# Looking up node rows with bfloat16 one-hots in three bfloat16 parts

### What does this kernel compute?

```python
x = sp(atomic_embedding)
g = f_ij @ Wg.T                                  # 400,000 edges x 64 -> 128
u = sp(x @ Wi.T + bi)
msg = sp(x[idx_j] @ Wj.T + bj) * g               # idx_j = dst, sorted
u = u + jax.ops.segment_sum(msg, idx_i, ...)     # idx_i = src, in no order
```

### What was edited?

The window is no longer kept in float32. It is split into three bfloat16 parts (the value rounded, what is left of it rounded, and what is left then), whose sum stands for the float32 row. The one-hot is written as bfloat16, and each lookup of a tile is three bfloat16 matmuls that add up in PSUM, instead of one in float32. The split of the next chunk's window is made during the chunk before: two copies by ScalarE (in groups 1 and 3) and two subtractions by VectorE (in groups 2 and 4), in turns. At the chunk's end ScalarE copies the three parts (128 x 384 bfloat16) where it copied the window (128 x 128 float32). The load buffer is given free by the first subtraction. For the first chunk all four steps of the split stand ahead of VectorE's first one-hots.

```diff
-            window = sb("p2_window", [P, P])
+            window_split = sb("p2_window_split", [P, 3, P], BF16)
+            window_rest = sb("p2_window_rest", [P, P])
+            window = sb("p2_window", [P, 3, P], BF16)
             wbase = sb("p2_wbase", [P, 1])
-            hot = sb("p2_hot", [P, 2, GE])
+            hot = sb("p2_hot", [P, 2, GE], BF16)
...
                         for k in range(GT):
                             col = slice(k * P, (k + 1) * P)
-                            m = pe.matmul(values_ps[:, col], hot[:, g % 2, col], window[:, :], start=True, stop=True)
+                            for n in range(3):
+                                m = pe.matmul(values_ps[:, col], hot[:, g % 2, col], window[:, n, :],
+                                              start=n == 0, stop=n == 2)
                         m.then_inc(looked_up, 1)
...
+                    def window_rests(c):
+                        dve.wait_ge(window_high, c + 1)
+                        if not isinstance(c, int) or c:
+                            dve.wait_ge(window_low, c)
+                        dve.tensor_tensor(window_rest[:, :], window_in[:, :], window_split[:, 0, :], ALU.subtract
+                                          ).then_inc(window_taken, 1)
+
+                    def window_lows(c):
+                        dve.wait_ge(window_mid, c + 1)
+                        dve.tensor_tensor(window_split[:, 2, :], window_rest[:, :], window_split[:, 1, :], ALU.subtract
+                                          ).then_inc(window_low, 1)
+
                     dve.wait_ge(split_made, 2)
+                    window_rests(0)
+                    window_lows(0)
                     bucket_hots(0, 0)
...
                             if nxt:
                                 place_rows(*nxt)
+                            if after is not None and g == 2:
+                                window_rests(c + 1)
+                            if after is not None and g == 4:
+                                window_lows(c + 1)
...
+                    def split_high(c):
+                        act.wait_ge(window_in_made, c * 16 + 16)
+                        if not isinstance(c, int) or c:
+                            act.wait_ge(window_set, c)
+                        act.copy(window_split[:, 0, :], window_in[:, :]).then_inc(window_high, 1)
+
+                    def split_mid(c):
+                        act.wait_ge(window_taken, c + 2)
+                        act.copy(window_split[:, 1, :], window_rest[:, :]).then_inc(window_mid, 1)
+
                     def set_window(c):
-                        act.wait_ge(window_in_made, c * 16 + 16)
+                        act.wait_ge(window_low, c + 1)
 
                         act.wait_ge(looked_up, c * CG + 2)
-                        act.copy(window[:, :], window_in[:, :]).then_inc(window_set, 1)
-                        act.wait_ge(window_set, c + 1)
-                        act.sem_inc(window_taken, 1)
+                        act.copy(window[:, :, :], window_split[:, :, :]).then_inc(window_set, 1)
...
                             if nxt:
                                 keep_ranks(*nxt, closes(*nxt))
+                            if after is not None and g == 1:
+                                split_high(c + 1)
+                            if after is not None and g == 3:
+                                split_mid(c + 1)
```

More of the change, by code:

```diff
@@ L1759, in gnn_kernel @@
                                                         sem("p2_window_set"))
+            window_high, window_mid, window_low = sem("p2_window_high"), sem("p2_window_mid"), sem("p2_window_low")
             sync_passed, scatters_passed = sem("p2_sync_passed"), sem("p2_scatters_passed")
@@ L2150, in keep_ranks @@
                             act.copy(ranks[:, :], rank_ps[:, GT - 1, :]).then_inc(ranks_kept, 1)
+                    split_high(0)
+                    split_mid(0)
                     set_window(0)
```

### What does the profiler show before the change?

One profiled execution on the slowest core, in us unless ns is written; L12 is line 12 of the kernel. 1 busy time (PEld: TensorE's weight loads), 2 busy tenths in 40 slices (PEclk: granted clock), 3 DMA queues, 4 the chain that ended last, 5 costly groups with the idle time before them and its releaser, 6 DMA issues. The chain is left out here.

```text
span 7485.3 us, 158870 instructions
## 1 busy us (share of the span) xinstructions
PE 6583.2 (88%) x41510; PEld 4782.8 (64%) x41510; DVE 5325.9 (71%) x21484; ACT 2404.5 (32%) x4535; POOL 4796.2 (64%) x4858
## 2 busy tenths in 40 slices
PE   5299999999999669999999999999999999998765
PEld 4166666666666446666777777777777777777633
DVE  7588888888888765555667766776766666766687
ACT  0255555555555432222111111111111121110154
POOL 0277777777777227777777777777777777774000
PEclk9599999999999766666889988998999988988887
DMA  1544444444444432222455545554555545555511
GB/s 43 157 120 134 118 134 130 122 134 121 132 134 120 141 115 82 81 81 81 140 143 147 144 136 143 145 145 133 148 145 145 146 136 144 146 143 176 182 55 37
DMA packets 557885, 947.63 MB, mean 127 GB/s; under 512 B 152829, under 2 KB 351738, under 8 KB 556954
## 3 DMA queue, kind: packets, MB, share of 16 engines
q1 hardware_dynamic: 378298, 575.82, 28.5%
q0 software_dynamic: 179296, 369.11, 16.1%
HBM read 577.94 MB, written 359.99 MB: 125 GB/s over the span
## 5 line engine op out<-in xcount | busy, mean ns | idle before, releaser
L1890 POOL DMA_INDIRECT sorted_rows<-p_out,p_sidx x3128 | 3115.8, 996 | 977.9 <-issue 938.5
L1146 POOL DMA_INDIRECT wgot<-y_parts,widx x1650 | 1599.0, 969 | 651.3 <-issue 515.5
L1228 PE MATMUL wdense_ps<-yb,wcounts 128*128 128x384 bf16 x8036 | 1652.0, 326 | 0.9 <-issue 0.9
L1373 ACT CAST wcounts<-wcounts_ps 128x686 bf16<-128x686 f32 x1476 | 1246.7, 845 | 897.1 <-PE wcounts_ps L1182 877.9
L1942 PE MATMUL p_back_ps<-p_back_hot,p_back 128*128 128x128 f32 x8000 | 1092.7, 295 | 35.3 <-DVE p_back_hot L2052 34.3
L2017 DVE TENSOR_SCALAR p_hot<-p_ends_ps,p_wbase 128x512 f32<-128x512 f32 x782 | 585.1, 748 | 751.3 <-PE p_ends_ps L1918 721.9
L1228 PEld LDWEIGHTS wdense_ps<-yb,wcounts 128*128 128x128 bf16 x8036 | 786.2, 98 | 458.3 <-issue 2.0
L1942 PEld LDWEIGHTS p_back_ps<-p_back_hot,p_back 128*128 128x128 f32 x8000 | 1003.2, 204 | 98.8 <-DVE p_back_hot L2052 44.3
L1926 PE MATMUL p_filt_ps<-p_wg,p_attr 64*128 64x128 f32 x6256 | 1058.6, 318 | 1.3 <-DMA p_attr<-in_attr_t 1.3
L1926 PEld LDWEIGHTS p_filt_ps<-p_wg,p_attr 64*128 64x128 f32 x6256 | 890.2, 216 | 200.5 <-issue 197.5
L1935 PE MATMUL p_values_ps<-p_window,p_hot 128*128 128x128 f32 x6256 | 1013.9, 313 | 0.0
(11 more groups left out here) (236 smaller groups left out, 6218.1 us busy)
## 6 DMA issues: line engine op xcount, KB each, us to landing
p_back<-sorted_rows SPq DMA_DIRECT2D x500, 516.0 KB
p_attr<-in_attr_t SPq DMA_DIRECT2D x782, 128.0 KB
sorted_rows<-zeros SPq DMA_DIRECT2D x39, 2515.5 KB
sorted_rows<-p_out,p_sidx POOLq DMA_INDIRECT x3128
wgot<-y_parts,widx POOLq DMA_INDIRECT x1650
p_rows<-rows_tab SPq DMA_DIRECT2D x782, 2.0 KB
y_parts<-yb SPq DMA_DIRECT2D x7, 1344.0 KB, 6.6
p_window_in<-v_tab SPq DMA_DIRECT2D x131, 64.0 KB
```

The costliest lines, as they stand in the source:

```text
L1146: pool.indirect_dma_start(out=got[:, par, t, :], out_offset=None, in_=y_parts, in_offset=bass.IndirectOffsetOnAxis(ap=idx[:, par, t:t + 1] ...
L1228: m = pe.matmul(sums_ps[:, par, 0:3 * P], counts[:, at, :], yb[:, at, :, :].rearrange("p n f -> p (n f)"), start=at == 0, stop=at == 2 * Y ...
L1373: act.copy(counts[:, half * YH:(half + 1) * YH, 2 * j * SPAN:(2 * j + 2) * SPAN].rearrange("p b (t d) -> p t b d", d=SPAN), counts_ps[:, b ...
L1890: pool.indirect_dma_start(out=sorted_rows, out_offset=bass.IndirectOffsetOnAxis(ap=sidx[:, g, k:k + 1], axis=0), in_=rows[:, g, k, :], in_ ...
```

### How fast was the old version?

| what | before |
|---|---|
| median of 3 runs | 7476.4 us |
| the profiled execution's own time | 7487.09 us |
| span of its profile | 7485.3 us |
| PE busy | 6583.2 us (88%) |
| PEld busy | 4782.8 us (64%) |
| DVE busy | 5325.9 us (71%) |
| ACT busy | 2404.5 us (32%) |
| POOL busy | 4796.2 us (64%) |
| message stage, first lookup to start of the last scatter | 2757.7 to 6833.6 us |
| PE's granted clock, 2757 to 3557 us | 0.66 to 0.72 |
| PE's granted clock, 3757 to 4357 us | 0.91 |

### What happened to the run time?

Run time went up by 1.1%.

The changed kernel takes 7564.3 us (median of 4 runs, 7560.79 to 7573.5) against 7480.5 us for the kernel before (4 runs, 7473.83 to 7494.76): a ratio of 1.011, with a 95% interval of 1.009 to 1.013. The profiled spans are 7571.7 and 7485.3 us, 86.4 us apart. The forecast was 7470 us.

A forecast was written before the change was run, and what follows sets the result against it. GpSimd's scatters were taken to bound the message stage, with at most 39.4 us removable; some 10 us saved by earlier products, less 3 to 5 us given back, left about 6 us less: 7470 us, range 7446 to 7496 us.

The forecast's parts named there:

- The scatters set the pace at their own rate: Message stage: GpSimd's 3,128 scatters, busy 3115.8 us, were taken to set the pace, with issue gaps of 0.30 us each.
- other engines hold them up for 39.4 us only: GpSimd's idle time spent waiting for other engines: 27.2 us for products, 12.2 us for places and low bits.
- A lookup costs 0.8 to 1.3 us with three bfloat16 parts: TensorE's lookup per group: estimated from twelve half-width weight loads, 1.6 us at the rank work's rate, less if closer.
- 0.3 us a group either way: TensorE's gain or loss per group from the new lookup, up to 235 us over 782 groups.
- What TensorE gains or loses is almost all off the path: Message stage: up to 235 us of TensorE's time changes, almost none on the path, as scatters keep their own rate.
- The split costs under 2 us a chunk between engines that have room: Per six-group chunk: two VectorE subtractions of about 0.29 us, two ScalarE copies of about 0.3, window copy 0.30 to 0.5.
- The first chunk's split and the longer window copy give back 3 to 5 us: Loss set against the gain: first chunk's split standing ahead of all else, plus ScalarE's longer window copy, 3 to 5 us.
- Earlier products save 10 us: GpSimd's waits, mostly for products: some 10 us of the 39.4 us expected to come off.
- issue gaps: GpSimd's own idle time between scatters, 0.30 us a scatter, 938.5 of its 977.9 us idle in the message stage.
- The strongest way to the other side: VectorE held up by ScalarE's parts in groups 2 and 4, or subtractions lengthening scatters: near 7510 us; slower by over 0.2%: 0.18.

### Why was the prediction wrong?

**The main cause.** The changed kernel is 84 us slower for two reasons. Most of it, 57 us, is that one operation of VectorE, the one-hots with which rows are loaded back and summed (two inputs in SBUF, 1.23 us), falls more often across the start of one of GpSimd's scatters, which then is longer by nearly what is left of the operation. Rows are loaded back in regions two to five of the message stage's five. The sum of the excess over their scatters rose from 118.5 to 175.6 us; with one input of the operation moved to PSUM it fell to 16.2 us in the changed kernel and 20.9 us in the one before, and the two kernels then differed by 25.9 us only. The second, 22.6 us, is that with the shorter lookup TensorE's clock stays at its low level (0.50 of 2.4 GHz) for the whole first region, where it averaged 0.69 before. A group of 512 edges then takes TensorE 5.21 us where its four scatters need 5.05. A fourth, useless matmul in each tile's lookup brought the clock back from 0.50 to 0.68 and the region from 844.4 to 822.2 us. The rest is 4.7 us of a later first scatter (2767.5 for 2762.8 us) and some 4 us of waits in the later regions; what follows the last scatter is 2 us shorter.

**Point by point.**

- *The scatters set the pace at their own rate, and other engines hold them up for 39.4 us only.* That they set the pace was right outside the first region. The step that failed is the second half: waits were counted from idle time alone, and a change of the scatters' own time was put at nothing. The mean scatter took 996 ns where the usual one takes 959, and the forecast read those 996 ns as its fixed price. In fact 119 us of waiting for VectorE were inside the busy time, and after the change 178 us. Nor was 39.4 us the most that could come off: with one input moved to PSUM the kernel before went from 7495.2 to 7384.9 us.
- *A lookup costs 0.8 to 1.3 us with three bfloat16 parts, against 1.16 us.* Right: 0.83 us at the full clock, against 1.06 us in most groups before (the forecast's row has the rarer 1.16), and 1.46 against 2.07 us at the half. The forecast's 0.3 us a group either way was wider than this range, which gives a loss of 0.14 us at most. TensorE's busy time for lookups fell from 1013.9 to 855.2 us.
- *What TensorE gains or loses is almost all off the path.* Wrong in the first region. The forecast says nothing of the clock, but it answered the change: 0.69 became 0.50, and 0.90 became 0.82 later on. At 0.50 TensorE was the slower engine by 0.16 us a group, and the region's 162 groups make 26 us of that, where 22.6 were measured. The Trainium skill, "TensorE: Matmul & The Clock Gate", section "What's actually happening", says that the array is throttled by default and that activity releases it. That less lookup work went with a lower clock, and a fourth matmul with a higher one, agrees in direction. But TensorE's rows also show it busy for 800.00 of 800 us at 0.50 (the ends of matmul records are modelled), and where the two differ the measurement decides.
- *The split costs under 2 us a chunk between engines that have room.* The sizes were right: 0.29 and 0.28 us for the subtractions, 0.30 us for each copy, 0.51 us for the window copy. But room on VectorE isn't the point; where its other work lands is. The split alone, with the float32 lookup kept, took 63 us more than the kernel before, as the excess rose from 118.5 to 177.6 us.
- *The first chunk's split and the longer window copy give back 3 to 5 us.* The first scatter starts 4.7 us later, but that isn't shown to be the split: with the lookup alone, and no split, it started at 2771.0 us, and with the split and a fourth matmul at 2763.0.
- *Earlier products save 10 us.* No: GpSimd's idle time outside its issue gaps went from 39.4 to 48.1 us, and the issue gaps, which hold the wait for TensorE in the first region, from 938.5 to 957.7 us.
- *The strongest way to the other side: slower by the split's waits or by scatters that its subtractions lengthen, near 7510 us.* The direction was right, and that a scatter can be lengthened by VectorE; the size was under half. It wasn't the subtractions: the scatters that start during one of them are longer by 2.8 us in all, and the lookup alone, with no subtraction, took 119 us more than the kernel before.

What stays open: what in TensorE's load lets its clock rise, and why the kernel before has VectorE's operations at such a good place. Of the 400 one-hots beside scatters, 166 fell within 0.3 us after a scatter's start, against 118 after the change. The runs show that both halves of the change spoil this, and not by which chain of waits each of them does.

### What carries over to other kernels?

The busy time of the engine that sets the pace may hold waits: compare the mean of its commonest instruction with its median (here 996 and 959 ns), and look at what the other engines do while it is long. Here that was worth more than the change: moving one 128-column input of VectorE's operation to PSUM made the kernel before 1.5% faster. A kernel whose bound engine can be held up so is sensitive to when everything else falls, and a change that costs nothing by its sizes can cost one per cent by its timing, as here. Where TensorE's clock alternates between its levels, don't count time taken from it as gain before the clock has been seen after the change.

### What did the runs show of the hardware that was not expected?

- A GpSimd scatter that starts while VectorE runs an operation with two float32 inputs in SBUF is longer by up to 1.0 us, nearly what is left of a 1.23 us operation. A comparison with two float16 inputs in SBUF (0.36 us) lengthened it by up to 0.20 us. With one of the inputs in PSUM there is no such effect, and VectorE's operation isn't slower for it (1.22 us).
- TensorE stayed at the low level of its clock for 800 us while its rows show it busy for all of them. With four more matmuls of 128 columns in each group it alternated between the levels, and a group that took 5.21 us at the low level took 5.64 us there and 3.16 us at the high one. The kernel with more work took 7527.1 us, against 7564.3.
- The two halves of the change, the lookup and the split, cost 119 and 63 us alone, and 84 us together.
